# Spectral convolution, last stage: the next image's column transform in every second unit, two banks at a time

## The diff under test

The column transform is no longer made in every unit. Units with an odd number make those of two units, 8 channels, one after the other into two neighbouring banks, and one ScalarE instruction copies both banks (1024 elements a partition). Even units have none, so their second `turn_back` is followed by the next unit's `residual`. The rotation of the banks 4 to 7 goes by `use_of(u)` and no more by `5 * u`. TensorE's waits follow it: the first turn back of an even unit waits for all adds of two units back, that of an odd one for two of them (before: three); the column transforms wait for two adds of their own unit (before: one, of each unit).

```diff
+def use_of(u):
+    return 10 * (u // 2) + 4 * (u % 2)
...
+            def copy_two_back(n, u, cur, bank):
+                act.wait_ge(ih_done, ROUNDS * n + u + 1)
+                nc.scalar.copy(rows_back[cur][:, :, PIECE * (u - 1):PIECE * (u + 1)],
+                               psum[:, bank:bank + 2, :].rearrange("p t f -> p (t f)").rearrange("p (o h) -> p h o", o=2 * PIECE)
+                               ).then_inc(ih_copied, 2)
...
                     silu(n, u, None if first else cur)
-                    if ahead:
-                        copy_rows_back(n + 1, u, 1 - cur, 4 + (5 * u + 4) % 4)
+                    if ahead and u % 2:
+                        copy_two_back(n + 1, u, 1 - cur, 4 + (use_of(u) + 4) % 4)
...
-                            bank = 4 + (b if last else (5 * u + b) % 4)
+                            bank = 4 + (b if last else (use_of(u) + b) % 4)
...
-                    fill = 5 * u if ahead else 0
+                    fill = use_of(u) if ahead else 0
                     if not (first and u == 0):
                         pe.wait_ge(silu_done, BAND * unit)
                         if not (first and u < 2):
-                            pe.wait_ge(added_part, 3 * (unit - 2) + (3 if ahead else 2))
-                        if u == 0:
-                            pe.wait_ge(added, unit - 1)
+                            if u == 0 or ahead and u % 2 == 0:
+                                pe.wait_ge(added, unit - 1)
+                            else:
+                                pe.wait_ge(added_part, 3 * (unit - 2) + 2)
                         turn_back(*back, 0, (4 + fill % 4, 4 + (fill + 1) % 4))
...
-                        if ahead:
+                        if ahead and u % 2 == 0:
                             pe.wait_ge(ih_copied, ROUNDS * (n + 1) + u)
                         turn_back(*back, 1, (4 + (fill + 2) % 4, 4 + (fill + 3) % 4))
-                    if ahead:
-                        if u == 0:
+                    if ahead and u % 2:
+                        if u == 1:
                             pe.wait_ge(modes_ready, n + 2)
-                        if not (first and u == 0):
-                            pe.wait_ge(added_part, 3 * (unit - 1) + 1)
-                        along_h_back(u, 4 + (5 * u + 4) % 4, modes[1 - cur])
+                        pe.wait_ge(added_part, 3 * (unit - 1) + 2)
+                        for two in range(2):
+                            along_h_back(u - 1 + two, 4 + (fill + 4 + two) % 4, modes[1 - cur])
```

## The program it belongs to

```python
x = x + _L0_conv_ref(_gn(x), w0, w1, res_w, res_b)       # x: (8, 256, 256, 64) f32, 32 groups

def _L0_conv_ref(x, w0, w1, res_w, res_b):
    res = jnp.einsum('nhwi,io->nhwo', x, res_w) + res_b
    x_ft = jnp.fft.rfft2(jnp.transpose(x, (0, 3, 1, 2)), s=(r, r), norm='ortho')
    out0 = jnp.einsum('nixy,xyio->noxy', x_ft[:, :, :m, :m], W0)        # m = 32, W complex
    out1 = jnp.einsum('nixy,xyio->noxy', x_ft[:, :, r - m:, :m], W1)
    out_ft[:, :, :m, :m], out_ft[:, :, r - m:, :m] = out0, out1         # the rest is zero
    y = jnp.transpose(jnp.fft.irfft2(out_ft, s=(r, r), norm='ortho'), (0, 2, 3, 1))
    return jax.nn.silu(y + res)
```

## The kernel as it stood

| | before |
|---|---|
| time, median of 3 (lowest to highest) | 1433.23 us (1432.51 to 1435.42) |
| profiled execution, its time / its span | 1431.54 / 1429.7 us |
| PE / PEld / DVE / ACT busy in the span | 1269.0 / 845.3 / 1100.2 / 590.3 us |
| `turn_back` matmuls (L797) | x4096, 175.1 us busy |
| `along_w_back` matmuls (L786) | x2048, 249.1 us busy |
| `residual` matmuls (L774) | x4096, 266.5 us busy |
| `along_h_back` matmuls (L761) | x4096, 140.7 us busy |
| silu (L445) | x256, 1021 ns each |
| copy of a column transform (L452) | x128, 585 ns each |
| add of x (L619) / transpose of x (L613) | x512, 685 ns / x128, 2301 ns each |
| busy from 800 to 900 us: PE / PEld / DVE / ACT | 100.00 / 68.72 / 82.34 / 42.94 us |
| granted clock of TensorE from 800 to 900 us | 1.00 |

### One profiled run, no edit

How to read it: one execution, slowest core, us unless ns; L and a number is a source line. 1 busy time by engine, 2 the same in 40 slices (tenths; PEclk the granted TensorE clock), 3 DMA queues, 4 the chain that set the end, 5 groups by cost and what they waited for, 6 DMA issues and landing times.

```text
span 1429.7 us, 56817 instructions
## 1 busy us (share of the span) xinstructions
PE 1269.0 (89%) x25666; PEld 845.3 (59%) x25666; DVE 1100.2 (77%) x2148; ACT 590.3 (41%) x844; POOL 114.9 (8%) x124
## 2 busy tenths in 40 slices
PE   4799889989977666756999999999999999999997
PEld 1344444444457666745666666666666666666654
DVE  5899999999856545430788888888878888888886
ACT  1334442443355444423444444444444444444332
POOL 0000000000013222214001001000010010000000
PEclk9999999999998999997999999999999999999999
DMA  9999999999988999977599999999999999999996
GB/s 323 349 349 347 349 346 343 348 347 345 343 254 279 361 364 367 365 242 241 208 361 354 397 367 371 383 345 400 364 364 376 361 379 371 361 364 360 366 373 249
DMA packets 349880, 491.02 MB, mean 343 GB/s; under 512 B 11562, under 2 KB 216394, under 8 KB 349642
## 3 DMA queue, kind: packets, MB, share of 16 engines
q1 hardware_dynamic: 338442, 470.62, 95.6%
q0 software_dynamic: 2496, 8.40, 2.5%
q10 hardware_dynamic: 8704, 8.39, 1.7%
HBM read 344.76 MB, written 142.61 MB: 341 GB/s over the span
## 4 chain that ended last, share of the span: by engine, by line
PE 63%; issue 5%; DMA 1%; ACT 0%; POOL 0%; DVE 0%; DVEq 0%; ACTq 0%; POOLq 0%
PE psum L774 18%; PE psum L786 16%; PE psum L797 10%; PE psum L747 10%; PE psum L761 9%; DMA work<-mixed_modes 0%; POOL work L346 0%; DVE ring L619 0%; DMA mixed_modes<-work 0%; ACT work L431 0%; ACT work L420 0%; ACT work L445 0%; ACT L445 0%; ACT work L430 0%; POOL work L335 0%
## 5 line engine op out<-in xcount | busy, mean ns | idle before, releaser
L619 DVE TENSOR_TENSOR ring<-psum,ring 128x512 f32<-128x512 f32 x512 | 329.2, 685 | 140.8 <-PE psum L797 135.3
L445 ACT ACTIVATE work<-psum 128x1024 f32<-128x1024 f32 x256 | 248.4, 1021 | 390.6 <-PE psum L786 390.5
L491 DVE BATCH_NORM_STATS2 cells<-ring 128x6 f32<-128x256 f32 x1024 | 339.0, 416 | 23.4 <-DMA ring<-x 23.3
L613 DVE STREAM_TRANSPOSE work<-ring 128x2048 f32<-128x2048 f32 x128 | 294.5, 2301 | 44.2 <-PE psum L774 44.2
L670 PE MATMUL psum<-ring,const 64*64 64x512 f32 x2048 | 240.1, 606 | 37.4 <-DMA ring<-x 26.3
L774 PE MATMUL psum<-work,w_cur 32*64 32x512 f32 x4096 | 266.5, 600 | 1.8 <-issue 1.1
L786 PE MATMUL psum<-const,spectrum 64*128 64x256 f32 x2048 | 249.1, 383 | 0.0
L797 PEld LDWEIGHTS psum<-const,work 64*128 64x128 f32 x4096 | 157.5, 139 | 117.2 <-issue 102.7
L786 PEld LDWEIGHTS psum<-const,spectrum 64*128 64x128 f32 x2048 | 185.7, 188 | 20.4 <-issue 0.8
L747 PE MATMUL psum<-ring,work 128*64 128x64 f32 x4096 | 139.3, 232 | 64.3 <-issue 61.2
L797 PE MATMUL psum<-const,work 64*128 64x64 f32 x4096 | 175.1, 225 | 1.5 <-DVE ring L619 1.5
(11 more groups left out here) (63 smaller groups left out, 530.4 us busy)
## 6 DMA issues: line engine op xcount, KB each, us to landing
ring<-x SPq DMA_DIRECT2D x256, 512.0 KB, 8.7
ring<-x SPq DMA_DIRECT2D x128, 1024.0 KB, 9.9
out<-ring SPq DMA_DIRECT2D x128, 1024.0 KB, 7.1
ring<-w SPq DMA_DIRECT2D x128, 512.0 KB, 8.3
mixed_modes<-work ACTq DMA_DIRECT2D x32, 256.0 KB
work<-mixed_modes POOLq DMA_DIRECT2D x16, 512.0 KB, 10.1
const<-table SPq DMA_DIRECT2D x1, 722.0 KB, 4.3
spare<-table SPq DMA_DIRECT2D x4, 0.0 KB
```

Of the source, the lines that this page charges most:

```text
L445: nc.scalar.activation(tail_cell[u % 2][:, :, i:i + 3:2, :].rearrange("p m r q -> p r m q"), psum[:, 2 * i:2 * i + 2, :].rearrange("p r (m ...
L491: ins = nc.vector.bn_stats(cells[:, n % 2, two, g:g + 2, :].rearrange("p e k -> p (e k)"), rows[:, :, 2 * g:2 * g + 4].rearrange("p h (e c ...
L613: nc.vector.transpose(xt[u % 2], x_flat[u % USLOTS]).then_inc(xt_ready, 1)
L619: ins = nc.vector.tensor_tensor(row, psum[:, bank, :], row, ALU.add)
```

## Measured

Change in run time: +3.0%.

The changed kernel takes 1473.97 us (1471.13 to 1476.30) where the kernel before took 1433.0 us beside it: 2.95% slower, ratio 1.0295 with a 95% interval of 1.0282 to 1.0309, about 41 us. The profiled execution has a span of 1469.3 us where that of before had 1429.7.

A forecast was written before the change was run, and what follows sets the result against it. TensorE, busy without a pause in the last stage, was taken to bound the kernel. 1433 us plus 47 (0.84 us for each of 56 pairs) less 3 for overlapping transforms gave about 1477 us, range 1465 to 1484.

The forecast's parts named there:

- The main cause: Last stage, residual after an even unit: no column transform covers silu, so it takes 2.77 us as in the last image, not 1.97.
- The even unit: Last stage, unit without a column transform: 5.83 us less 1.01 for the transform, 4.82 us.
- The odd unit: Last stage, unit with two column transforms: 5.66 us as in the last image plus 2 x 1.01, 7.68 us.
- two transforms back to back: Odd units, TensorE: 1.01 us each, perhaps overlapping by 0.05 us a pair, 3 us back over the kernel.
- the new waits and the double copy: Last stage: waits for VectorE's adds and ScalarE's double copy (perhaps 1.0 us) fall after the slowed residual and cost nothing.
- The other side: Even unit's silu ends in time, second transform hides a fifth: pair 0.2 us less, kernel about 1422 us; chance of faster 0.03.

## Looking back

### Why the prediction was right, and which term was too large

The prediction was 1477 us, within 1465 to 1484. The kernel took 1473.97 us, 41 us more than the 1433 us of before.

**The main cause, foreseen.** In an even unit the changed kernel has nothing between the second turn back and the next unit's residual. The residual writes the PSUM banks that ScalarE's silu is still reading, so it waits for the silu, and takes 2.77 us where it took 1.97 us. This comes once in each of 56 pairs of units. Taking the silu away shows it: with the silus of even units in images 1 to 6 cut to an eighth, the changed order took 1437.1 us where the kernel before took 1430.4 beside it, so a loss of 2.95% shrank to 0.43%, and the undisturbed pair fell from 12.36 to 11.55 us. The same cut in the kernel before gave nothing (ratio 1.0001): there the column transform covered the silu. Filling the gap shows it as well: about 0.98 us of idle matmul work in each of 49 even units brought the residual back to 1.97 us and cost only 0.4% of the time, some 6 us for 48 us of work. The clock is no rival: the granted clock of TensorE was 1.00 in both kernels over the images that have pairs (from 700 us on).

**A quarter of the residual goes ahead, and the whole wait is paid all the same.** The silu works in two instructions, each for two of the four banks. When the residual starts, the first has freed its banks. The kernel issues half of the matmuls of all four banks and then the other half, so only 8 of the 32 stand ahead of the first that has to wait. Those 8 start before the silu's end at 1002.13 or within 0.03 us of it, the other 24 from 1002.18 on; the second half for the free banks doesn't overtake the first half for the others. The Trainium skill, page "TensorE: Matmul & The Clock Gate", section "Step-by-step: what each phase is for", says that TensorE pulls weight loads ahead but keeps matmuls in program order. The trace agrees on the order. Undisturbed, the first 8 matmuls start within 0.05 us (1008.86 to 1008.90) and the next from 1009.34 on; held up, the starts of the first 8 are spread over 0.80 us, from 1001.36 to 1002.16. Why these 8 gain nothing by their early start is not shown. Whether another order, with both halves of the free banks first, would make use of the wait was not tried. The 0.31 us that the profile puts down to ScalarE at the held-up load is less than the 0.80 us by which the residual grew; the length of the same group of 32 matmuls is the better measure.

**The even unit: right.** 4.82 us was forecast (5.83 less 1.01 for the transform), and 4.82 us is what the chain of waits shows, from 1008.93 to 1013.75.

**The odd unit: forecast 0.14 us too long.** 7.68 us was forecast: 5.66 for a unit with the slow residual, as in the last image, and two transforms of 1.01. The chain shows 7.54. The term that was mis-sized is that of two transforms back to back: 1.89 us and not 2.02. The prediction had allowed 0.05 us for their overlap, and it was 0.13. It is the only gain on the path that the traces show, and it is seen alone where the silu was cut: the pair of the changed order then takes 11.55 us against 11.67 before. By the same pairs the wait costs 0.82 us (12.36 less 11.54). 0.82 lost less 0.12 gained gives the 0.70 us that a pair got longer: 39 us in 56 pairs. The 2 us or so left of the 41 are of the size of the irregular pauses on TensorE (5.9 us in the changed kernel and 2.5 us before, in the profiled executions, without the first pair of the stage).

**The total: nearer than its terms.** With 0.13 us of overlap in place of 0.05 the forecast would have been about 1472 us, and it had no term for the pauses, which added about 3 us. That the two misses have opposite signs, and the total came within 3 us, is luck.

**No cost from the new waits and the double copy: right.** One double copy (1.01 us) or two single ones (1.07 us) both run beside the residual, and the double copy is done 3 us before the next turn back needs its banks; with single copies the undisturbed pair stayed at 12.36 us, and the time's interval (ratio 1.0303 to 1.0354) overlaps that of the changed kernel (1.0282 to 1.0309). The trace of the changed kernel shows no wait of TensorE for VectorE or for a copy in its seven images with column transforms.

**The other side.** The prediction named as the way to a faster kernel a silu that ends in time and a second transform that hides a fifth of itself. The silu did not end in time. With it shortened, and an eighth of the second transform hidden (0.13 of 1.01 us), the pair did come out below that of before, by 0.12 us. The whole kernel did not (0.43% slower), as the first image kept its full silus.

### What to carry to other kernels

Before work is gathered into fewer, larger blocks on the engine that sets the time, ask what each small block covers where it stands: here 1.01 us of independent matmuls hid the last 0.8 us of another engine's read of the banks that come next. Look for a stage of the same kernel that already runs without the block; the last image had none and showed the 2.77 us residual before anything was changed. A busy share of 100% doesn't mean that an engine never waits: TensorE showed 100.00 of 100 us before and 99.72 after, while the same 32 matmuls grew from 1.97 to 2.77 us, so compare the lengths of like groups.

### What was not expected of the hardware

TensorE made irregular pauses that the profile puts down to "issue", time in which it waited for nothing that the profile shows. In the profiled executions, and without the first pair of the stage, disturbed units lost 2.5 us in the kernel before and 5.9 us in the changed one. With 98 matmul instructions added (two to an even unit) they lost 6.8 us, and with 1568 added (32 to an even unit, as many weight loads beside them) 29 us, pairs of up to 16.5 us among them. So two fillers of nearly the same length, 0.98 and 1.01 us, cost 6 us and 32 us of the kernel's time (ratios 1.0335 and 1.0520 against 1.0295). They differ in the number of instructions and in the part of the array that they use.

The kept traces show one thing more. From 695 to 1340 us, matmuls that follow each other start more than 0.6 us apart 12 times with the 1568 instructions added, 3 times in the changed kernel and once before; over all seven traces it is 35 times. Each of the 35 gaps begins 0.2 to 2.2 us after the start of a packet of 16 KB on DMA queue q8, which the profile calls "instruction"; such packets come only every 6.6 to 7.1 us. In the pause from 1116.97 to 1118.64, the packet starts at 1116.34. That TensorE ran short of instructions there would fit this and would speak for their number; no run varied it, and the cause stays open.
